# Squares over pairs of chunks, two PSUM banks each for gate and up products, and one shared bank for turned tensors, with a new order of work on every engine

### What does this kernel compute?

```python
x = x + tanh(g_xattn[0]) * wkv(time_decay, time_first, layernorm(x), ctx_2048)
h = layernorm(x)                         # 2048 tokens x 512
gate = bit_linear(h, w_gate)             # 512 -> 2048
up = bit_linear(h, w_up)                 # 512 -> 2048
a = up * square(relu(gate))
a = a * rsqrt(mean(a * a) + 1e-6) * subln_weight
x = x + tanh(g_ffn[0]) * bit_linear(a, w_down)   # 2048 -> 512

def bit_linear(x, w):                    # both are quantised, w to -1, 0, 1
    s = 127 / max(abs(x)) per row;  xq = clip(round(x * s), -128, 127) / s
    m = 1 / mean(abs(w));           wq = clip(round(w * m), -1, 1) / m
    return xq @ wq.T
```

### Which lines change?

The Square runs once for two chunks (1024 columns) in place of once a chunk, after both ReLUs, on a tile of four chunks. Gate products have two banks of their own and up products two others: a gate product now waits for the ReLU of two chunks earlier and an up product for VectorE's product of two chunks earlier. For that the bank of the turned WKV result is given up, and `turn_y`, `turn_xq` and `turn_q` take turns in one bank, each waiting for the reader of the turn before. The lists of calls of all engines and the order of loads are written anew, also in the weight stage (where VectorE has one sum of magnitudes and one ternary step less, ScalarE one sum more and GpSimd one ternary step more) and in the last batches.

```diff
+        relu_sq = sb("relu_sq", [P, 4, CH])
         trash = sb("trash", [P, I], BF16)
...
         am_part = sb("am_part", [P, 3])
 
-        ps_gu = [psum(f"ps_gu{i}") for i in range(3)]
+        ps_gate = [psum(f"ps_gate{i}") for i in range(2)]
+        ps_up = [psum(f"ps_up{i}") for i in range(2)]
         ps_wkv = stack.enter_context(nc.psum_tensor("ps_wkv", [P, 2, 512], F32))
         ps_exp, ps_ev = ps_wkv[:, 0, :], ps_wkv[:, 1, :]
-        ps_y = psum("ps_y")
-        ps_turn_q = psum("ps_turn_q")
-        ps_q = ps_turn_q[:, :].bitcast(F16).rearrange("p (m t) -> p m t", m=IT // 2)
+        ps_turn = psum("ps_turn")
+        ps_y = ps_turn[:, :]
+        ps_q = ps_turn[:, :].bitcast(F16).rearrange("p (m t) -> p m t", m=IT // 2)
         ps_q_last = ps_exp.bitcast(F16).rearrange("p (m t) -> p m t", m=IT // 2)
         ps_xq = ps_q[:, 0:KT, :]
         ps_out = psum("ps_out")
-        ps_out_last = [ps_out[:, 0:C // 2], ps_y[:, 0:C // 2]]
+        ps_out_last = [ps_out[:, 0:C // 2], ps_gate[0][:, 0:C // 2]]
...
         last_b = Batch(B - 1)
 
         def gate_bank(g):
-            return ps_gu[2 * g % 3]
+            return ps_gate[g % 2]
 
         def up_bank(g):
-            return ps_gu[(2 * g + 1) % 3]
+            return ps_up[g % 2]
 
...
 
             load_x(Batch(0))
+            load_x(Batch(1))
             load_v(Batch(0))
-            load_x(Batch(1))
+            load_w(0, 1)
+            load_w(0, 3)
+            load_w(0, 2)
             load_w(0, 0)
-            load_w(0, 3)
-            load_w(0, 1)
-            load_w(0, 2)
+            load_w(1, 3)
+            load_v(Batch(1))
+            load_w(1, 0)
             load_w(1, 1)
-            load_w(1, 3)
             load_w(1, 2)
-            load_w(1, 0)
-            load_v(Batch(1))
             load_x(Batch(2))
+            load_w(2, 0)
+            load_w(2, 3)
+            load_w(2, 2)
+            load_w(2, 1)
             load_subln()
+            load_v_again(Batch(2))
             load_x_again(Batch(3))
-            load_w(2, 2)
-            load_w(2, 3)
...
                 last.then_inc(exp_turned, 1)
 
+            turn_reader = None
+
+            def turn_bank_for(done, count):
+                nonlocal turn_reader
+                if turn_reader is not None:
+                    pe.wait_ge(*turn_reader)
+                turn_reader = (done, count)
+
             def turn_y(b, s):
 
                 pe.wait_ge(y_done, b.n + 1)
-                if not (b.n == 0 and s == 0):
-                    pe.wait_ge(x2_done, SL * b.n + s)
+                turn_bank_for(x2_done, SL * b.n + s + 1)
                 for k in range(KT):
                     last = pe.transpose(ps_y[:, k * P:(k + 1) * P], numer[:, k, s * P:(s + 1) * P], ident[:, :])
...
                 pe.wait_ge(z_rounded, SL * b.n + s + 1)
                 if b.n == 0 and s == 0:
                     pe.wait_ge(ident16_set, 1)
-                if s == 0 and b.n > 1:
-                    pe.wait_ge(q_t_ready[1], SL * b.n - 2)
-                elif s == 0 and b.n == 1:
-                    pe.wait_ge(xq_t_ready, 2)
-                elif s == 1 and b.n > 0:
-                    pe.wait_ge(q_t_ready[1], SL * b.n - 1)
-                elif s == 1:
-                    pe.wait_ge(xq_t_ready, 1)
+                turn_bank_for(xq_t_ready, SL * b.n + s + 1)
                 for k in range(KT):
...
                 if g > 1:
-                    pe.wait_ge(act_done, g - 1)
+                    pe.wait_ge(relu_done, g - 1)
                 for k in range(KT):
                     last = pe.matmul(gate_bank(g)[:, :], xq_t[:, b.parity, k, s * P:(s + 1) * P],
                                      wg[:, k, j * CH:(j + 1) * CH], start=(k == 0), stop=(k == KT - 1))
                 last.then_inc(gate_ready, 1)
                 if new_weights:
                     pe.wait_ge(w_ternary[1][j], 1)
-                if g > 0:
-                    pe.wait_ge(relu_done, g)
+                if g > 1:
+                    pe.wait_ge(act_done, g - 1)
                 for k in range(KT):
                     last = pe.matmul(up_bank(g)[:, :], xq_t[:, b.parity, k, s * P:(s + 1) * P],
...
                 else:
                     pe.wait_ge(q_done, g + 1)
-                if h == 1:
-                    pe.wait_ge(q_t_ready[0], g + 1)
-                elif b.n < B - 1:
-                    pe.wait_ge(xq_t_ready, g + 3)
-                else:
...
                     pe.wait_ge(ps_out_read, SL * B - 1)
                 else:
-                    pe.wait_ge(x2_done, SL * B)
+                    pe.wait_ge(relu_done, NCH * SL * B)
                 for m in range(IT):
                     if m == 0:
...
             for n in range(1, B - 2):
-                prev, b, nxt, third, fourth = Batch(n - 1), Batch(n), Batch(n + 1), Batch(n + 2), Batch(n + 3)
-                turn_y(nxt, 1)
+                prev, b, nxt, third = Batch(n - 1), Batch(n), Batch(n + 1), Batch(n + 2)
+                down(prev, 0)
+                gate_up(b, 0, 2)
+                turn_xq(b, 1)
+                gate_up(b, 0, 3)
+                turn_exp(third, 0)
+                turn_y(nxt, 0)
+                gate_up(b, 1, 0)
+                turn_q(prev, 1, 0)
                 gate_up(b, 1, 1)
                 turn_q(prev, 1, 1)
+                down(prev, 1)
+                turn_y(nxt, 1)
                 gate_up(b, 1, 2)
-                down(prev, 1)
+                gate_up(b, 1, 3)
                 turn_xq(nxt, 0)
+                turn_q(b, 0, 0)
                 turn_exp(third, 1)
-                gate_up(b, 1, 3)
                 gate_up(nxt, 0, 0)
-                turn_q(b, 0, 0)
                 gate_up(nxt, 0, 1)
                 turn_q(b, 0, 1)
-                down(b, 0)
-                gate_up(nxt, 0, 2)
-                turn_xq(nxt, 1)
-                gate_up(nxt, 0, 3)
-                turn_y(third, 0)
-                if n < B - 3:
-                    turn_exp(fourth, 0)
-                gate_up(nxt, 1, 0)
-                turn_q(b, 1, 0)
-
...
             gate_up(Batch(7), 0, 0)
             gate_up(Batch(7), 0, 1)
-            turn_q(Batch(6), 0, 0)
-            gate_up(Batch(7), 0, 2)
-            gate_up(Batch(7), 0, 3)
             turn_q(Batch(6), 0, 1)
             down(Batch(6), 0)
+            gate_up(Batch(7), 0, 2)
             turn_xq(Batch(7), 1)
+            gate_up(Batch(7), 0, 3)
+            turn_q(Batch(6), 1, 0)
             gate_up(Batch(7), 1, 0)
             gate_up(Batch(7), 1, 1)
-            turn_q(Batch(6), 1, 0)
+            turn_q(Batch(6), 1, 1)
             gate_up(Batch(7), 1, 2)
-            turn_q(Batch(6), 1, 1)
             gate_up(Batch(7), 1, 3)
+            down(Batch(6), 1)
             turn_q(Batch(7), 0, 0)
-            down(Batch(6), 1)
             turn_q(Batch(7), 0, 1)
             down(Batch(7), 0)
...
                                   scale=-1.0).then_inc(recip_done, 1)
 
-            def relu_square(b, s, j):
+            def relu(b, s, j):
                 g = NCH * (SL * b.n + s) + j
                 sc.wait_ge(gate_ready, g + 1)
-                if not (b.n == 0 and s == 0 and j < 2):
-                    sc.wait_ge(act_done, g - 1)
-                sc.activation(relu_sq[:, j % 2, :], gate_bank(g)[:, :], ACT.Relu).then_inc(relu_done, 1)
-                sc.wait_ge(relu_done, g + 1)
-                sc.activation(relu_sq[:, j % 2, :], relu_sq[:, j % 2, :], ACT.Square).then_inc(square_done, 1)
+                if not (b.n == 0 and s == 0):
+                    sc.wait_ge(act_done, g - 3)
+                sc.activation(relu_sq[:, j, :], gate_bank(g)[:, :], ACT.Relu).then_inc(relu_done, 1)
+
+            def square(b, s, h):
+                g = NCH * (SL * b.n + s) + 2 * h
+                sc.wait_ge(relu_done, g + 2)
+                pair = relu_sq[:, 2 * h:2 * h + 2, :]
+                sc.activation(pair, pair, ACT.Square).then_inc(square_done, 1)
 
...
-            relu_square(Batch(0), 0, 0)
-            relu_square(Batch(0), 0, 1)
+            weight_ternary(1, 0)
+            weight_abs(2, 3)
             invert_denom(Batch(1), 1)
-            weight_abs(2, 1)
-            relu_square(Batch(0), 0, 2)
-            weight_abs(2, 0)
+            relu(Batch(0), 0, 0)
+            relu(Batch(0), 0, 1)
             ln2_quant(Batch(0), 1)
-            exp_k(Batch(2))
-            ln2_center(Batch(1), 0)
+            square(Batch(0), 0, 0)
             evict_xq(Batch(0), 1)
-            relu_square(Batch(0), 0, 3)
+            relu(Batch(0), 0, 2)
+            weight_round(2, 3)
+            relu(Batch(0), 0, 3)
+            weight_round(2, 1)
+            square(Batch(0), 0, 1)
+            ln2_square(Batch(1), 0)
+            relu(Batch(0), 1, 0)
             ln2_center(Batch(1), 1)
-            ln2_square(Batch(1), 0)
-            relu_square(Batch(0), 1, 0)
+            sum_squares(Batch(0), 0)
             ln2_square(Batch(1), 1)
```

(219 more changed lines are left out.)

196 lines of the change are left out of this document (84 added, 112 removed).

### What does the profiler show before the change?

One profiled execution on the slowest core, in us unless ns is written; L12 is line 12 of the kernel. 1 busy time (PEld: TensorE's weight loads), 2 busy tenths in 40 slices (PEclk: granted clock), 3 DMA queues, 4 the chain that ended last, 5 costly groups with the idle time before them and its releaser, 6 DMA issues.

```text
span 264.5 us, 4102 instructions
## 1 busy us (share of the span) xinstructions
PE 211.7 (80%) x1238; PEld 110.9 (42%) x1238; DVE 230.3 (87%) x378; ACT 234.4 (89%) x375; POOL 208.1 (79%) x282
## 2 busy tenths in 40 slices
PE   0113227776499998999899989998999999998985
PEld 0112112232244544554455445544554454454544
DVE  5888999999999999899989999999999965686581
ACT  5589898799999999999999999999999989887930
POOL 1305995958989998999899988988999899998720
PEclk9999999799999999999999999999999999999999
DMA  6999999250000312031212211210101000200022
GB/s 226 393 387 387 392 353 381 112 161 1 0 0 0 121 41 79 9 114 45 76 18 102 70 53 40 83 40 0 40 2 41 0 4 1 79 2 0 0 79 82
DMA packets 15638, 26.54 MB, mean 100 GB/s; under 512 B 897, under 2 KB 5377, under 8 KB 15489
## 3 DMA queue, kind: packets, MB, share of 16 engines
q1 hardware_dynamic: 15328, 26.22, 28.0%
q10 hardware_dynamic: 288, 0.07, 0.1%
HBM read 22.09 MB, written 4.19 MB: 99 GB/s over the span
## 4 chain that ended last, share of the span: by engine, by line
PE 51%; POOL 17%; DVE 10%; issue 8%; DMA 6%; ACT 5%; SPq 1%; DVEq 0%; POOLq 0%; ACTq 0%
PE ps_out L445 16%; PE ps_gu L405 13%; PE ps_gu L413 13%; DMA stage_a<-w_gate_t 6%; POOL stage_b L1278 4%; PE ps_turn_q L431 3%; DVE stage_b L887 2%; POOL wu L1323 2%; POOL ratio L1260 2%; DVE out_sb L965 2%; PE ps_y L375 2%; POOL stage_b L1315 1%; POOL wg L1323 1%; DVE ps_wkv L819 1%; DVE am L854 1%
## 5 line engine op out<-in xcount | busy, mean ns | idle before, releaser
L1278 POOL TENSOR_TENSOR stage_b<-stage_b,subln_b 128x512 f32<-128x512 f32 x63 | 79.6, 1276 | 0.7 <-issue 0.2
L405 PE MATMUL ps_gu<-wg,xq_t 128*128 128x512 bf16 x256 | 67.9, 389 | 9.6 <-DVE stage_b L887 5.6
L413 PE MATMUL ps_gu<-wu,xq_t 128*128 128x512 bf16 x256 | 67.4, 387 | 3.4 <-POOL wu L1323 3.4
L445 PE MATMUL ps_out<-wd,stage_q 128*128 128x512 f16 x240 | 54.6, 379 | 1.2 <-ACT stage_q L622 0.7
L887 DVE TENSOR_TENSOR stage_b<-ps_gu,relu_sq 128x512 f32<-128x512 f32 x64 | 43.5, 683 | 8.5 <-ACT relu_sq L642 7.7
L642 ACT ACTIVATE relu_sq<-relu_sq 128x512 f32<-128x512 f32 x64 | 40.4, 631 | 2.0
L640 ACT ACTIVATE relu_sq<-ps_gu 128x512 f32<-128x512 f32 x64 | 37.5, 585 | 3.6 <-PE ps_gu L405 3.6
L413 PEld LDWEIGHTS ps_gu<-wu,xq_t 128*128 128x128 bf16 x256 | 25.3, 99 | 35.1 <-POOL wu L1323 4.0
L405 PEld LDWEIGHTS ps_gu<-wg,xq_t 128*128 128x128 bf16 x256 | 23.5, 100 | 35.1 <-issue 7.1
L828 DVE TENSOR_TENSOR_SCAN hist<-decay_row,ps_wkv 128x1024 f32<-128x1024 f32 x16 | 36.5, 2280 | 0.2
L892 DVE TENSOR_REDUCE am<-stage_b 128x1 f32<-128x2048 f32 x15 | 34.2, 2279 | 2.4 <-POOL stage_b L1278 2.3
(11 more groups left out here) (111 smaller groups left out, 335.5 us busy)
## 6 DMA issues: line engine op xcount, KB each, us to landing
x_in<-x SPq DMA_DIRECT2D x8, 512.0 KB, 4.5
v_in<-ctx_v SPq DMA_DIRECT2D x8, 512.0 KB, 4.0
stage_a<-w_gate_t SPq DMA_DIRECT2D x4, 1024.0 KB, 11.9
stage_b<-w_up_t SPq DMA_DIRECT2D x4, 1024.0 KB, 14.5
out<-out_sb SPq DMA_DIRECT2D x15, 256.0 KB, 2.3
stage_a<-w_down_t SPq DMA_DIRECT2D x2, 1024.0 KB, 7.9
stage_q<-w_down_t SPq DMA_DIRECT2D x2, 1024.0 KB, 12.5
subln_b<-subln SPq DMA_DIRECT2D x1, 1024.0 KB, 11.6
```

What stands on the lines that cost most here:

```text
L405: last = pe.matmul(gate_bank(g)[:, :], xq_t[:, b.parity, k, s * P:(s + 1) * P], wg[:, k, j * CH:(j + 1) * CH], start=(k == 0), stop=(k == ...
L413: last = pe.matmul(up_bank(g)[:, :], xq_t[:, b.parity, k, s * P:(s + 1) * P], wu[:, k, j * CH:(j + 1) * CH], start=(k == 0), stop=(k == KT ...
L445: last = pe.matmul(ps_out[:, :], q_t[:, s, m, :], wd[:, m, :], start=(m == 0), stop=(m == IT - 1))
L1278: pool.tensor_tensor(act_g[:, s, c], act[:, s, c], subln_b[:, c], ALU.mult).then_inc(act_g_done, 1)
```

### How long did it take before?

| | us | share of the span |
|---|---|---|
| time, median of 3 runs (266.01 to 266.58) | 266.3 | |
| time of the profiled execution | 266.34 | |
| its span | 264.5 | |
| TensorE busy (matmul) | 211.7 | 80% |
| VectorE busy | 230.3 | 87% |
| ScalarE busy | 234.4 | 89% |
| GpSimd busy | 208.1 | 79% |

### What happened to the run time?

Slower: a run takes 1.9% more time than it did.

The changed kernel takes 271.5 us (median of 4 runs, 271.08 to 271.88) against 266.4 us (median of 4 runs, 266.01 to 267.33): slower, ratio 1.0191, 95% interval 1.0166 to 1.0216. Its profiled execution has a span of 269.5 us, 5.0 more than before.

The account below looks back on a forecast made before the run. No engine alone was taken to set the pace; a pass was priced as TensorE's 25.1 us plus a 1.1 us stall. Loop about 1 us and end about 1 us slower, weight work 1 us back: 267.0 us, range 262.0 to 271.5.

Parts of the forecast that it names:

- The sign: Whole kernel: slower, given a chance of 0.46, against 0.41 for faster and 0.13 for within 0.2%.
- the term for the loop: Steady passes: a stall added to TensorE's 25.1 us makes 26.2 a pass, about 1 us slower over five passes.
- the waits at the end: End of kernel: two turns of one slice follow each other behind an eviction of 1024 columns, costing about 1 us.
- The weight stage: Weight work before the loop: its new order, with less of it on VectorE, was guessed to give back 1 us.
- The wait that it named: End of a pass: the quantised tensor's turn waits for the shared bank behind ReLU, paired Square and eviction; stall 1.1 us.
- Five equal passes: Loop: each of five passes was taken to grow from 26.03 to 26.2 us, 0.2 more, about 1 us in all.
- ScalarE's saving: ScalarE in the loop: paired Squares save 0.8 us a pass, but free no time because TensorE and VectorE keep their work.
- The pair's price: ScalarE: one Square over two chunks costs about 1.05 us, 0.2 less than two single Squares.

### Why was the prediction wrong?

The prediction said 267.0 us, about 1 us slower, with an upper bound of 271.5; the kernel took 271.5 us, 5.1 us slower. The sign held; the size failed, in the term for the loop and in the waits at the end. That the sign held is in part luck: slower had been given a chance of 0.46 and faster 0.41.

- **The weight stage.** The new order of weight work was guessed to give back 1 us. The first down product starts at 75.72 us instead of 76.72: 1.0 us. The number was a guess without a sum behind it, and no run shows which part of the new weight work gave it.
- **The loop, the step that failed.** The prediction took TensorE's busy time in a pass, 25.1 us, added one wait of 1.1 us, and came to 26.2 us a pass and 1 us in all; every other wait was put at nothing. The passes take 26.8 us instead of 26.0. The wait that it named is there and is 1.32 us: the quantised tensor's turn (its transpose on TensorE) stands right behind the turned layer-norm output in one bank, which ScalarE evicts behind ReLU (0.58), paired Square (1.06) and its own 0.58 us. The two waits of the kernel before, 0.28 and 0.93 us, are gone. But three new waits were left out: two up products wait 0.26 and 0.35 us for VectorE's product of two chunks earlier, and the turned WKV result waits 0.14 us for the shared bank. The first of these products begins as its paired Square ends; for the second the Square had ended 5.5 us earlier, and the product stands behind other work in VectorE's list. Together TensorE waits 2.07 us in a pass, over about 24.8 us of work (0.3 us less than its busy time); before it waited 1.2 us.
- **Five equal passes.** The prediction set its 26.2 us against 26.03 us in all five passes. The stretch from batch 0's first down product to batch 5's grew by 3.8 us, and 1.7 us of that lie in its last pass. There VectorE has no layer-norm statistics to take; in the kernel before this took a wait of 0.93 us away and the pass was 25.09 us, while the changed kernel, with the same statistics left out, still took 26.81 us.
- **The end.** Two turns of one slice behind an eviction were priced at 1 us: the second turn waits 1.38 us, where the kernel before waited 0.63 us for VectorE, so they cost 0.75 us. Another 1.5 us, net, was put at nothing and lost in batches 6 and 7, where five up products wait 0.27 to 0.57 us for VectorE, which there waits for the paired Square, and one turn waits 0.94 us for GpSimd's quantised tensor. When the first of the two turns was put back ahead of the down product, the kernel took 276.6 us: the quantised tensor comes 3.3 us too late for that place.
- **ScalarE's saving.** The prediction held that it would free no time. Over four passes ScalarE is busy 98.6 us instead of 100.1, 0.4 a pass where 0.8 was reckoned, and the passes are longer all the same. The pair's price was right, 1.06 us against 1.05 forecast. What was not seen is what the pair is worth within the new order: with single Squares, each behind its ReLU, the kernel took 278.9 us, so the pair is not what makes the kernel slower in sum.

**The main cause of the outcome** is waits between the engines in their new lists: the same amount of work on TensorE (24.8 us a pass) with 2.07 us of waiting instead of 1.2, and in the last pass and in batches 6 and 7 waits that the kernel before did not have. That the time went into these waits is shown by the traces; that they come of the new order around the shared bank is argued, as the banks and the order were not changed one without the other. It is not one wait that could be taken out. With the turned layer-norm output in a gate bank the 1.32 us wait was gone and the mean pass fell by only 0.3 us, to 26.5 (270.3 us); the rest came back as waits for GpSimd's quantised tensor and VectorE's product. With VectorE's product moved ahead of the statistics as well, the wait for it was gone too and the pass stayed at 26.5 (269.7 us), now with a wait for ScalarE's eviction within the down product. Taking out a wait did not add up: by these traces, several chains through different engines have almost the same length.

That the layer-norm output and the quantised tensor share a bank is not new, as both kernels do that; the diff put their turns next to each other, where the kernel before had the turned exponentials and two pairs of gate and up products between them. The turned WKV result, which is new in the bank, waits 0.14 us there.

What stays open: how to get under 26.5 us a pass when the two waits are out. The trace of that run shows a ring of just this length: 17.3 us of ScalarE without a gap, from the ReLU behind a down product to the end of a paired Square, then VectorE's product, the up product that waits for it, and TensorE's way through the next down product to the next such ReLU. VectorE's own list reaches the same product at the same time. This was read from the trace and not tested. Nor were the new banks tried in the old order by themselves: there the turned WKV result of slice 1 stands ahead of the turn that its reader's earlier work depends on, so with one shared bank the two would wait for each other; the order has to change with the banks.

### What carries over to other kernels?

Where three engines are each over 90% busy in fixed lists, a change of order is priced by the chain of waits through all of them, and not by adding one new wait to the busiest engine: list for each product what must end before it, in the place where it now stands. When tensors take turns in one PSUM bank, put other work of TensorE between two turns, and count the reader's whole queue ahead of its read. An experiment that removes the longest wait shows what it is worth only in the length of the pass; here 1.3 us of waiting were worth 0.3. A pass that lacks a piece of work is a cheap clue to what holds the others: here the pass without the statistics was 0.9 us shorter before the change and no shorter after it.

### What did the runs show of the hardware that was not expected?

A Square over 512 columns takes 0.631 us and one over 1024 takes 1.057, so 0.83 ns a column and 0.205 us fixed, and a pair saves 0.2 us. The Trainium skill, page "ScalarE: Activation LUTs", section "What ACT_TABLE_LOAD costs", gives 0.833 ns an element and 186 ns fixed for an ACTIVATE with immediate scale and bias; by that, as an estimate, a pair would save 0.19 us. The traces agree with the slope, and nearly with the fixed part, for which the measured 0.205 us stands.

TensorE's busy time of 25.1 us a pass held more than its work: from start to start the instructions without waits make about 24.8 us. The Trainium skill, page "Trainium Kernel Development and Optimization", section "Performance Expectations", calls matmul busy time a bad metric of the distance to the roofline because matmuls are pipelined; the trace agrees, by 0.3 us a pass here.
